# A two-layer attention and expert kernel on one core: the order of all steps rewritten, the head's transposes split, three semaphores more

## The chip, the core and the metric

One core of one Trainium2 chip. The metric is the device time of one execution in microseconds (us), the median of repeated runs.

## The reference, cut to what matters

Four batches of 256 rows with 256 features, and 1601 memory tokens for each batch. All is float32.

```python
x = x + xattn0(layernorm(x), ctx, mask)
x = x + moe(layernorm(x), Wr, Wg, Wu, Wd)
x = x + xattn1(layernorm(x), W_qkv, W_o, ..., ctx, ctx, 54)
x = x + ffn(layernorm(x), w1, w2)
...
scores = scores - jnp.max(scores, axis=-1, keepdims=True)
thr = jax.lax.top_k(scores, clip_k)[0][..., -1:]
scores = jnp.where(scores < thr, -jnp.inf, scores)
att = jax.nn.softmax(scores, axis=-1)
...
sel = topk_idx == i
w_i = jnp.sum(topk_w * sel.astype(x.dtype), axis=-1, keepdims=True)
h = jax.nn.silu(x @ Wg[i]) * (x @ Wu[i])
output = output + w_i * (h @ Wd[i])
...
h = bitlinear(x, w1)
h = jax.nn.gelu(h, approximate=False)
return bitlinear(h, w2)
```

The second attention keeps only the 54 largest of 1601 scores of each row. The expert layer sends each row to the two best of 8 experts. `bitlinear` rounds activations to 8 bits and weights to -1, 0, 1.

## The kernel before, in words

The 1024 rows are eight row tiles of 128, numbered 0 to 7; two tiles make one batch. There are four stages for a tile: the first attention, the expert layer, the second attention and the last feed-forward layer. The expert layer works on two groups, group 0 of tiles 0 to 3 and group 1 of tiles 4 to 7. In each group the rows are routed (`router`, `rank`, `pos`), scattered by expert to a buffer in memory (`scat`, POOL), and read back (`xgl`, SP) as 15 expert tiles of 128 rows, each of which belongs to one expert. An expert tile is transposed (`xgT`), multiplied with its expert's weights (`GU`, line L1026, then `down`, L1036) and stored (`yst`, SP). Then each row tile gathers its two results (`gat`, POOL, L613) and adds them (`upd`, DVE, L1267).

The second attention of a tile normalizes (`norm.3`, L1144), transposes (`xT.3`, L925), makes the query (`qT`, L1052) and the scores in four key chunks of 402, 400, 400 and 399 columns (`s3`, L943), each copied by ScalarE into a row (`s3e`, L769). DVE then finds the threshold. It folds the row into pairwise larger and smaller halves (`pairH` L1300, `pairL` L1302), takes the eight largest of a half (`maxH` L1309, `maxL` L1316) and strikes them out (`repH` L1321, `repL` L1326), seven times for the larger half and four for the smaller, merges both lists (`merge`, `thr`) and cuts the row at the threshold (`cut`, L1345). PE transposes the cut row (`pT`, L957), multiplies with the values (`pvm`, L974) and the output weights (`wo`), and `x3` (L1361) adds the result. The last layer follows (`xabs` L1393, `xmul`, `q4`, `up` L1076, `gelu`, `gabs` L1418, `h4T` L1087, `dn`, `fin` L1440). The first attention uses the same lines on PE, with `s1` for the scores.

Which engine does what, and in what order, is written out by hand in one text, `ORDER`, of 1455 names such as `s3.2.1` (scores of tile 2, key chunk 1). Every engine walks through the whole list and issues the steps that are its own, so each engine runs its steps in this order and waits, step by step, for semaphores that other steps count up. What a buffer holds and when it is free follows from the same list:

```python
T_BY, T_USE = ring("xT", "pT", "xgT", "q4", "h4T", "h4U")
```

numbers the users of the two transpose banks in the order of the list. Weight loads of an expert tile (`wg` and `wd`, SP, L543 and L550) need the tile's expert number, which DVE leaves in `tile_e`; SP reads it into a register when the `wg` step of the tile comes (L537). At the head, step `warm` runs ten transposes of the identity (L929) before the first real transpose. For the last two tiles, 6 and 7 (`TAIL`), the steps `cent`, `xmul` and `gmul` run on DVE, for tiles 0 to 5 on ScalarE.

Of the kernel before, what the change touches and what calls it, by code (L numbers as in the profile page):

```python
# [78 lines left out]
pT.1.0.1 ldk.1.1.2 ldk.3.0.1 xTe.1.1 max1.1 exp1.1 pvm.1.0.0 var.1.2 rstd.1.2 pTe.1.0.1 s1.2.0 mask.1 pT.1.0.2
pTe.1.0.2 pvm.1.0.1 s1.2.2 pT.1.0.3 s1e.2.0 wload.1 r1.0 pTe.1.0.3 pvm.1.0.2 norm.1.2 s1e.2.2 pT.1.1.0 s1.2.3 pT.1.1.1  # L80
pvm.1.0.3 x1.0 pTe.1.1.0 s1e.2.3 s1.2.1 pTe.1.1.1 rstd.1.3 s1e.2.1 s1.3.1 pvm.1.1.0 max1.2 exp1.2 pT.1.1.2 s1.3.2
pTe.1.1.2 pT.1.1.3 wqa.1 ldk.1.2.2 s1e.3.1 s1e.3.2 ldk.1.2.1 pvm.1.1.1 pT.1.2.0 pvm.1.1.2 ldv.1.1.0 pTe.1.1.3
pvm.1.1.3 pTe.1.2.0 s1.3.0 x1.1 s1.3.3 s1e.3.0 ldv.1.1.1 pT.1.2.1 stats.2.0 aggr.2.0 wqs.1 s1e.3.3 ldk.1.2.3 xT.1.2
xTe.1.2 pvm.1.2.0 pTe.1.2.1 wqb.1 mask.2 ldk.1.2.0 ldv.1.1.2 pT.1.2.2 ldv.1.1.3 zero ldv.3.0.1 pT.1.2.3 s1.4.1
pTe.1.2.3 var.2.0 max1.3 rstd.2.0 s1.4.2 exp1.3 wload.2 r1.1 pTe.1.2.2 pvm.1.2.1 s1e.4.1 pvm.1.2.2 s1e.4.2 norm.2.0
pT.1.3.0 pTe.1.3.0 pvm.1.2.3 pT.1.3.1 pTe.1.3.1 s1.4.0 pT.1.3.2 s1e.4.0 s1.4.3 x1.2 pvm.1.3.0 s1e.4.3 pTe.1.3.2 max1.4
pT.1.3.3 pTe.1.3.3 xT.2.0 pvm.1.3.1 ldv.1.2.0 wqa.2 coef_e exp1.4 ldk.3.0.3 pvm.1.3.2 ldv.1.2.1 pvm.1.3.3 s1.5.3 x1.3
s1.5.1 xTe.2.0 ldv.3.0.3 ldv.3.0.0 norm.1.3 pT.1.4.0 ldk.3.0.0 ldv.1.2.3 stats.2.1 s1e.5.3 s1.5.0 pTe.1.4.0 ldk.1.3.3
router.0 pT.1.4.1 pTe.1.4.1 ldv.1.2.2 ldk.3.0.2 ldk.1.3.1 aggr.2.1 s1e.5.1 var.2.1 rstd.2.1 norm.2.1 rt1.0 xT.2.1
s1e.5.0 xTe.2.1 s1.5.2 ldk.1.3.0 router.1 rt1.1 xT.1.3 pvm.1.4.0 rank.0 s1e.5.2 max1.5 xTe.1.3 s1.6.3 pos.0 pvm.1.4.1  # L90
mask.3 exp1.5 pT.1.4.2 ldk.1.3.2 pTe.1.4.2 pT.1.4.3 s1e.6.3 wg.0.0 pTe.1.4.3 scat.0.0 wd.0.0 scat.2.0 s1.6.0 pT.1.5.0
pTe.1.5.0 r1.2 pvm.1.4.2 scat.2.1 wg.0.1 pT.1.5.1 scat.1.0 pTe.1.5.1 wd.0.1 pvm.1.4.3 pT.1.5.2 wg.0.2 scat.3.0 s1.6.1
wqs.2 x1.4 pvm.1.5.0 scat.0.1 pT.1.5.3 pvm.1.5.1 pTe.1.5.2 s1e.6.1 scat.1.1 pvm.1.5.2 s1e.6.0 wd.0.2 s1.7.1 s1.6.2
s1e.7.1 pTe.1.5.3 scat.3.1 xgl.0.0 xgl.0.1 xgT.0.0 pvm.1.5.3 xgl.0.3 wqb.2 xgT.0.1 egap.0 x1.5 xgTe.0.0 xgl.0.2 GU.0.0
xgTe.0.1 rt2.0 xgT.0.3 silu.0.0 mul.0.0 ldv.1.3.1 xgTe.0.3 ldv.1.3.0 xgT.0.2 s1e.6.2 GU.0.1 silu.0.1 xgTe.0.2 mul.0.1
stats.2.2 down.0.0 GU.0.2 xgl.0.5 aggr.2.2 xgl.0.4 ye.0.0 xgT.0.4 wg.0.3 wd.0.3 down.0.1 GU.0.3 max1.6 silu.0.2 ye.0.1
mul.0.2 wg.0.4 silu.0.3 xgl.0.6 yst.0.0 wd.0.4 wg.0.5 down.0.2 wd.0.5 xgTe.0.4 s1.7.3 GU.0.4 wg.0.6 s1e.7.3 ye.0.2
silu.0.4 xgT.0.5 yst.0.1 xgl.0.7 mul.0.3 xgTe.0.5 down.0.3 ye.0.3 xgT.0.6 GU.0.5 xgl.0.8 xgTe.0.6 mul.0.4 wd.0.6
silu.0.5 wg.0.7 down.0.4 xgT.0.7 yst.0.2 xgT.0.8 wd.0.7 var.2.2 mul.0.5 ye.0.4 GU.0.6 xgl.0.9 down.0.5 wg.0.8 xgTe.0.7
silu.0.6 exp1.6 s1.7.2 xgl.0.11 GU.0.7 yst.0.3 xgTe.0.8 mul.0.6 pT.1.6.0 xgT.0.9 ye.0.5 down.0.6 wd.0.8 silu.0.7  # L100
yst.0.4 ye.0.6 mul.0.7 xgTe.0.9 pTe.1.6.0 xgl.0.10 GU.0.8 xgT.0.11 pT.1.6.1 wg.0.9 silu.0.8 down.0.7 wd.0.9 ye.0.7
wg.0.10 xgl.0.12 yst.0.6 xgTe.0.11 mul.0.8 GU.0.9 s1.7.0 xgT.0.10 s1e.7.2 s1e.7.0 silu.0.9 mul.0.9 down.0.8 pTe.1.6.1
yst.0.5 egap.1 xgTe.0.10 wd.0.10 max1.7 xgl.0.14 wg.0.11 rstd.2.2 pT.1.6.2 ye.0.8 GU.0.10 exp1.7 silu.0.10 down.0.9
xgl.0.13 pTe.1.6.2 wd.0.11 GU.0.11 ye.0.9 mul.0.10 yst.0.7 xgT.0.12 silu.0.11 wg.0.12 norm.2.2 wd.0.12 wg.0.13
down.0.10 yst.0.8 xgTe.0.12 xT.2.2 xgT.0.13 GU.0.12 wd.0.13 wg.0.14 ye.0.10 xTe.2.2 xgTe.0.13 mul.0.11 xgT.0.14
yst.0.9 silu.0.12 mul.0.12 down.0.11 xgTe.0.14 rt2.1 ldv.1.3.3 GU.0.13 ye.0.11 silu.0.13 down.0.12 wd.0.14 coef
mul.0.13 r1.3 GU.0.14 ye.0.12 down.0.13 silu.0.14 mul.0.14 pT.1.6.3 yst.0.10 ye.0.13 pT.1.7.0 down.0.14 yst.0.11
ldv.1.3.2 yst.0.12 ye.0.14 pvm.1.6.0 pvm.1.6.1 pTe.1.6.3 pvm.1.6.2 yst.0.13 yst.0.14 gat.1.0 gat.1.1 gat.0.0 gat.0.1
# [1360 lines left out]
```

## Time and profile before

| | |
|---|---|
| median of 3 runs | 409.37 us (408.64 to 410.01) |
| the profiled execution | 410.86 us |
| its span | 409.1 us |
| PE busy | 356.7 us (87%), 2124 matmuls |
| DVE busy | 286.0 us (70%), 698 instructions |
| ScalarE (ACT) busy | 188.4 us (46%) |
| mean granted clock of PE | 0.958 |
| moved by DMA | 76.41 MB, mean 187 GB/s |

The span is the time between the first and the last instruction that the profiler saw on the core; the time of the execution contains it. An engine's busy time is a sum over stages that are limited by different engines. PE, DVE, ACT, POOL and SP are the matrix, vector, scalar, general and transfer-issuing engines; SPq is SP's queue of transfers, PEld PE's weight loads.

### The profile page before, as it was taken

What the parts mean: (1) busy time and instruction counts of PE and PEld (TensorE: products, weight loads), DVE (VectorE), ACT (ScalarE), POOL (GpSimd) and SP (SyncE); (2) the same over time, 40 slices, a digit from 0 to 9 for tenths busy, and PEclk for the clock granted to TensorE, in tenths of its full rate; (3) what the DMA queues carried; (4) which work ended last, traced back from release to release, by engine and by line L of the source; (5) the groups of instructions that cost most, each with busy time, mean ns of one, the idle gap of its engine ahead of it and who ended that gap; (6) DMA issues with size and microseconds to landing.
All of it is one profiled execution on the core that took longest, in us unless ns stands there. A gap on an engine that the chain in (4) does not pass through costs nothing.

```text
span 409.1 us, 6797 instructions
## 1 busy us (share of the span) xinstructions
PE 356.7 (87%) x2124; PEld 284.2 (69%) x2124; DVE 286.0 (70%) x698; ACT 188.4 (46%) x355; POOL 70.7 (17%) x151
## 2 busy tenths in 40 slices
PE   4999999999999999788989998878986496668994
PEld 3576867778888888555868997755864365646873
DVE  2613543626312216799997999597999999999955
ACT  1354344522357623233438655414546354743492
POOL 3010000070000007271222211542000012000010
PEclk9999999999999999999999999969998889686999
...
GB/s 234 282 223 102 244 351 305 290 295 188 291 316 279 261 182 108 97 232 215 271 275 242 329 287 241 211 144 10 171 106 195 6 39 34 16 249 0 73 26 53
DMA packets 70811, 76.41 MB, mean 187 GB/s; under 512 B 5356, under 2 KB 69496, under 8 KB 70776
## 3 DMA queue, kind: packets, MB, share of 16 engines
...
q14 instruction: 17, 0.14, 0.1%
...
## 4 chain that ended last, share of the span: by engine, by line
PE 46%; DVE 25%; DMA 9%; issue 9%; SPq 5%; POOL 3%; ACT 2%; ACTq 0%; POOLq 0%; DVEq 0%
PE S L943 12%; PE A L970 9%; PE GU L1026 9%; DVE cand_h L1309 4%; PE O L1036 4%; DVE fold L1321 4%; PE T L957 3%; DVE cand_l L1316 3%; PE A L974 3%; DMA xg<-xs 3%; DMA wg_ring<-Wu 2%; DMA yg<-ys,idx_u 2%; DVE fold L1326 2%; SPq L543 2%; DVE row L1345 2%
## 5 line engine op out<-in xcount | busy, mean ns | idle before, releaser
L1026 PEld LDWEIGHTS GU<-xgT,wg_ring 128*128 128x128 f32 x480 | 56.7, 192 | 6.6 <-issue 5.0
L1026 PE MATMUL GU<-xgT,wg_ring 128*128 128x128 f32 x480 | 59.1, 277 | 2.4 <-DMA wg_ring<-Wu 1.5
L693 ACT ACTIVATE pT<-T 128x512 f32<-128x512 f32 (+1 forms) x64 | 32.4, 513 | 49.7 <-PE T L957 44.1
L974 PEld LDWEIGHTS A<-pT,v_sb 128*128 128x128 f32 (+1 forms) x416 | 51.0, 198 | 5.3 <-issue 2.6
L974 PE MATMUL A<-pT,v_sb 128*128 128x128 f32 (+1 forms) x416 | 52.8, 282 | 2.0 <-DMA v_sb<-ctx 1.3
L1309 DVE MAX8 cand_h<-fold 128x8 f32<-128x801 f32 x56 | 54.4, 981 | 0.1
L943 PE MATMUL S<-k_sb,qT 128*128 128x400 f32 (+2 forms) x128 | 49.5, 526 | 4.0 <-ACT row L769 1.7
L943 PE MATMUL S<-k_sb,xT 128*128 128x400 f32 (+2 forms) x128 | 48.7, 518 | 0.8 <-ACT xT L678 0.8
L970 PE MATMUL A<-v_sb,pT 128*128 128x256 f32 (+1 forms) x208 | 48.6, 380 | 0.2 <-ACT pT L693 0.2
L1321 DVE MATCH_REPLACE8 fold<-cand_h,fold 128x801 f32<-128x801 f32 x48 | 46.8, 977 | 0.0
L957 PE MATMUL T<-ident,row 128*128 128x128 f32 (+1 forms) x208 | 34.0, 285 | 12.9 <-ACT pT L693 7.6
L1155 DVE CUSTOM_DVE_ANT_0 row<-S,mask_add 128x400 f32<-128x400 f32 (+2 forms) x32 | 18.0, 570 | 36.3 <-PE S L943 24.1
L970 PEld LDWEIGHTS A<-v_sb,pT 128*128 128x128 f32 (+1 forms) x208 | 38.2, 190 | 6.5 <-issue 0.9
L957 PEld LDWEIGHTS T<-ident,row 128*128 128x128 f32 (+1 forms) x208 | 26.3, 147 | 18.7 <-ACT pT L693 8.5
L943 PEld LDWEIGHTS S<-k_sb,qT 128*128 128x128 f32 x128 | 24.1, 200 | 20.3 <-issue 3.4
L943 PEld LDWEIGHTS S<-k_sb,xT 128*128 128x128 f32 x128 | 24.1, 197 | 15.4 <-issue 1.9
L1036 PE MATMUL O<-wd_ring,hid 128*128 128x256 f32 x120 | 31.3, 383 | 0.8 <-ACT y_sb L721 0.5
L1316 DVE MAX8 cand_l<-fold 128x8 f32<-128x801 f32 x32 | 31.5, 983 | 0.0
L592 POOL TENSOR_TENSOR rstd<-var_eps,minus_half 128x2 f32<-128x2 f32 (+1 forms) x16 | 10.2, 639 | 104.2 <-DVE var_eps L1129 104.2
L707 ACT ACTIVATE hid<-GU 128x256 f32<-128x256 f32 x30 | 11.5, 384 | 34.5 <-PE GU L1026 34.4
L769 ACT ACTIVATE row<-S 128x400 f32<-128x400 f32 (+2 forms) x32 | 16.0, 504 | 24.2 <-PE S L943 24.2
L613 POOL DMA_INDIRECT yg<-ys,idx_u x16 | 16.7, 1043 | 49.5 <-DMA ys<-y_sb 45.2
...
## 6 DMA issues: line engine op xcount, KB each, us to landing
v_sb<-ctx SPq DMA_DIRECT2D x36, 512.0 KB, 5.0
...
k_sb<-ctxT SPq DMA_DIRECT2D x16, 400.0 KB, 5.2
...
```

The lines of the kernel that those rows point to most:

```text
L613: pool.indirect_dma_start(yg[:, i % NYG, :], None, ys[g][:, :], bass.IndirectOffsetOnAxis(ap=idx_u[:, t, r:r + 1], axis=0)) \
L693: act.activation(pT[0:r, i % NPT, :, :].rearrange("p a s -> p (a s)")[:, 0:w], t_bank("pT", *key)[0:r, 0:w], ACT.Copy).then_inc(pTe_done, 1)
L943: mm = pe.matmul(s_bank(*step)[:, 0:w], lhs[:, k, :], k_sb[:, l // 2, c, k, 0:w], start=k == 0, stop=k == KC - 1)
L957: mm = pe.transpose(t_bank(*step)[0:r, a * P:(a + 1) * P], src[:, m * P:m * P + r], ident[:, :])
L970: mm = pe.matmul(A_bank[:, 0:D], pT[0:r, j, a, :], v[0:r, a, :], start=m == 0, stop=m == NMC - 1)
L974: mm = pe.matmul(A_bank[:, o * P:(o + 1) * P], v[0:r, a, o * P:(o + 1) * P], pT[0:r, j, a, :], start=m == 0 and o == 0, stop=m == NMC - 1 ...
L1026: mm = pe.matmul(gu_bank(*key)[:, a * F + f * P:a * F + (f + 1) * P], wg_ring[:, w % NWG, a, k, f * P:(f + 1) * P], cols[:, k, :], start=k ...
L1036: mm = pe.matmul(O_bank[:, 0:D], hid[:, i % NHID, f, :], wd_ring[:, w % NWD, f, :], start=f == 0, stop=f == F // P - 1)
L1155: dve.tensor_tensor_reduce(out=row1[:, t % 2, c0:c0 + w], in0=s_bank("s1", t, c)[:, 0:w], in1=mask_add[:, c0:c0 + w], scale=1.0, scalar=BE ...
L1309: dve.max(cand_h[:, t % 2, 8 * r:8 * r + 8], fold[:, t % 2, 0:HALF]).then_inc(maxH_done, 1)
L1316: dve.max(cand_l[:, t % 2, 1 + 8 * r:9 + 8 * r], fold[:, t % 2, HALF:RW]).then_inc(maxL_done, 1)
L1321: dve.match_replace(part, cand_h[:, t % 2, 8 * r:8 * r + 8], part, BELOW_ALL).then_inc(repH_done, 1)
```

## The change

The text `ORDER` is written anew: the same 1455 steps in another order, and one step `warm.1` more. `WARM` goes from 10 to 5, so `warm.0` and `warm.1` together still make ten transposes; they now write a transpose bank and wait for it to be free (`t_free`), as other users of these banks do. Expert tiles are worked in another order, in group 0 as 1, 0, 4, 2, 3, 6, 9, 7, 8, 5, 10, 11, 13, 14, 12, in group 1 as 2, 1, 0, 4, 3, 7, 6, 5, 9, 8, 12, 13, 10, 11, 14, and the weight loads of different expert tiles are mixed. SP reads an expert number whenever the tile of a `wg` or `wd` step is another than that of the one before it, 57 times in the new list, once for each of the 30 tiles in the old one. `cent`, `xmul` and `gmul` of tiles 6 and 7 count on semaphores of their own.

```diff
-WARM = 10
+WARM = 5
...
-ldx.0 stats.1.0 aggr.1.0 var.1.0 rstd.1.0 norm.1.0 warm.0 xT.1.0 xTe.1.0 ldx.2 ldk.1.0.3 ldk.1.0.1 s1.0.1 ldk.1.0.2
...
+ldx.0 ldx.1 ldk.1.0.1 ldk.1.0.2 ldk.1.0.3 ldx.2 ldk.1.0.0 stats.1.0 fixed aggr.1.0 var.1.0 stats.1.1 rstd.1.0 norm.1.0
+aggr.1.1 warm.0 warm.1 xT.1.0 var.1.1 rstd.1.1 ldx.3 xTe.1.0 ldv.1.0.1 mask.0 ldv.1.0.0 s1.0.2 ldv.1.0.3 ldv.1.0.2
...
+SIDE = {side: {step: i + 1 for op in ("cent", "xmul", "gmul")
+               for i, step in enumerate(s for s in STEPS if s[0] == op and (s[1] in TAIL) == side)} for side in (False, True)}
...
+_next = 0
+for _step in STEPS:
+    if _step[0] == "warm":
+        T_USE[_step] = min(_next, len(T_BY) - 1)
+    elif _step in T_USE:
+        _next += 1
...
+        def side(op, t):
+
+            done = {"cent": (cent_done, cent2_done), "xmul": (xmul_done, xmul2_done), "gmul": (gmul_done, gmul2_done)}[op]
+            return done[t in TAIL], SIDE[t in TAIL][op, t]
...
+            chosen = {}
+
+            def expert_of(g, j):
+
+                if (g, j) not in chosen:
+                    chosen.clear()
+                    sp.wait_ge(tile_done, n("pos", g))
+                    chosen[g, j] = sp.value_load(tile_e[0:1, g, j:j + 1], min_val=0, max_val=E - 1)
+                return bass.ds(chosen[g, j], 1)
...
+                    expert = expert_of(g, j)
                     if op == "wg":
-                        if g < NG:
-                            sp.wait_ge(tile_done, n("pos", g))
-                            expert = sp.value_load(tile_e[0:1, g, j:j + 1], min_val=0, max_val=E - 1)
...
                 elif op == "warm":
+                    t_free(step)
                     for _ in range(WARM):
-                        pe.transpose(GU_bank[0][:, 0:P], ident[:, :], ident[:, :])
+                        pe.transpose(t_bank(*step)[:, 0:P], ident[:, :], ident[:, :])
...
-                    pe.wait_ge(xmul_done, n("xmul", t))
+                    pe.wait_ge(*side("xmul", t))
...
-                       .then_inc(cent_done, 1)
+                       .then_inc(cent2_done, 1)
```

Three places in the program show what moved. Lines of PE and DVE are 24 higher in the changed kernel. The first is PE, from the routing of group 1 to its first expert products. `S` rows are score steps (four matmuls in the trace, two here), `O<-xT,wq_sb` a query, `T<-ident,xg` the transpose of scattered rows, `GU` the first expert product. Before:

```order
L943 MATMUL S1<-k_sb,qT 128x399 x2
L943 MATMUL S0<-k_sb,qT 128x400 x2
L1052 MATMUL O<-xT,wq_sb 128x128 x4
L943 MATMUL S1<-k_sb,qT 128x402 x2
L943 MATMUL S0<-k_sb,qT 128x400 x2
L1052 MATMUL O<-xT,wq_sb 128x128 x4
L943 MATMUL S1<-k_sb,qT 128x399 x2
L943 MATMUL S0<-k_sb,qT 128x402 x2
L943 MATMUL S1<-k_sb,qT 128x400 x2
L943 MATMUL S0<-k_sb,qT 128x399 x2
L1005 MATMUL T1<-ident,xg 128x128 x2
L1005 MATMUL T0<-ident,xg 128x128 x2
```

And now:

```order
L967 MATMUL S0<-k_sb,qT 128x400 x2
L967 MATMUL S1<-k_sb,qT 128x399 x2
L948 MATMUL T0<-ident,xn 128x128 x2
L1076 MATMUL O<-xT,wq_sb 128x128 x4
L967 MATMUL S0<-k_sb,qT 128x400 x2
L967 MATMUL S1<-k_sb,qT 128x399 x2
L967 MATMUL S0<-k_sb,qT 128x400 x2
L967 MATMUL S1<-k_sb,qT 128x402 x2
L1029 MATMUL T1<-ident,xg 128x128 x2
L1029 MATMUL T0<-ident,xg 128x128 x2
L1050 MATMUL GU1<-xgT,wg_ring 128x128 x8
```

Of the thirteen score steps that were ahead of the first `GU` (these eight, three more behind the routing and two ahead of it) five now come later, with the queries of tiles 2 and 3: the eight that are left are these six and two ahead of the routing.

The second place is DVE, from the normalization of group 1's last tiles for the router (`xn2`) to the copy of the last logits, with which the routing begins. `x_res<-yg,w_top` rows are the updates that take up what was gathered, `bn`, `mv` and `var_eps` statistics for the second attention. Before:

```order
L1144 TENSOR_SCALAR xn2<-x_res,mv,rstd 128x256 x2
L1267 SCALAR_TENSOR_TENSOR x_res<-yg,w_top,x_res 128x256 x2
L1117 BN_STATS bn<-x_res 128x6
L1207 TENSOR_SCALAR egap1<-egap 128x2
L1208 RECIPROCAL w_top<-egap1 128x2
L1209 TENSOR_TENSOR w_top<-egap,w_top 128x2
L1267 SCALAR_TENSOR_TENSOR x_res<-yg,w_top,x_res 128x256
L1117 BN_STATS bn<-x_res 128x6
L1123 BN_AGGR mv<-bn 128x2 x2
L1129 TENSOR_SCALAR var_eps<-mv 128x1
L1182 COPY logits<-O 128x16
```

And now:

```order
L1141 BN_STATS bn<-x_res 128x6
L1153 TENSOR_SCALAR var_eps<-mv 128x2
L1147 BN_AGGR mv<-bn 128x2
L1168 TENSOR_SCALAR xn2<-x_res,mv,rstd 128x256 x2
L1153 TENSOR_SCALAR var_eps<-mv 128x1
L1206 COPY logits<-O 128x16
```

Updates, statistics and weights of tiles 2 and 3 have left this place; between the normalization and the copy one row is left.

The third place is DVE again, from the second of tile 4's two updates to tile 4's normalization (the last row); the first update stands two rows ahead of the first row here, with one `repL` between, in both. Before:

```order
L1267 SCALAR_TENSOR_TENSOR x_res<-yg,w_top,x_res 128x256
L1309 MAX cand_h<-fold 128x8
L1267 SCALAR_TENSOR_TENSOR x_res<-yg,w_top,x_res 128x256
L1117 BN_STATS bn<-x_res 128x6
L1267 SCALAR_TENSOR_TENSOR x_res<-yg,w_top,x_res 128x256
L1123 BN_AGGR mv<-bn 128x2
L1117 BN_STATS bn<-x_res 128x6
L1129 TENSOR_SCALAR var_eps<-mv 128x1
L1361 SCALAR_TENSOR_TENSOR x_res,sum4<-O,r3,x_res 128x256
L1123 BN_AGGR mv<-bn 128x2
L1393 TENSOR_REDUCE xabs<-xn4 128x1
L1144 TENSOR_SCALAR xn<-x_res,mv,rstd 128x256
```

And now:

```order
L1291 SCALAR_TENSOR_TENSOR x_res<-yg,w_top,x_res 128x256
L1379 RECIPROCAL r3<-sum3 128x1
L1141 BN_STATS bn<-x_res 128x6
L1147 BN_AGGR mv<-bn 128x2
L1379 RECIPROCAL r3<-sum3 128x1
L1153 TENSOR_SCALAR var_eps<-mv 128x1
L1340 MAX cand_l<-fold 128x8
L1168 TENSOR_SCALAR xn<-x_res,mv,rstd 128x256
```

Two updates of tile 5, statistics of tile 5, the addition `x3.1` and the maximum `xabs.0` have left this place, two reciprocals have come, and in place of a `maxH` there is a `maxL`.

## Rows read from the trace of the kernel before

**Rows 1.** Page: busy times, then DMA issues (out<-in, count, KB each, us to landing).

```profile
PE 356.7 (87%) x2124; PEld 284.2 (69%) x2124; DVE 286.0 (70%) x698; ACT 188.4 (46%) x355; POOL 70.7 (17%) x151
...
v_sb<-ctx SPq DMA_DIRECT2D x36, 512.0 KB, 5.0
...
k_sb<-ctxT SPq DMA_DIRECT2D x16, 400.0 KB, 5.2
```

**Rows 2.** Stretches: us, busy us by engine, PE's clock, DMA share, GB/s.

```profile
97.00:150.00 53.00, 51.51 (x368) 46.07 (x367) 16.14 (x53) 27.26 (x59) 0.72 (x1) 1.00 0.87 275
...
176.00:193.00 17.00, 14.79 (x58) 8.45 (x56) 16.90 (x26) 5.70 (x13) 7.56 (x8) 1.00 0.81 259
193.00:254.00 61.00, 57.28 (x415) 51.23 (x415) 57.99 (x94) 33.03 (x78) 12.59 (x18) 1.00 0.89 276
...
264.00:281.00 17.00, 13.38 (x52) 9.31 (x52) 14.75 (x38) 5.05 (x13) 6.47 (x9) 0.80 0.36 105
281.00:369.00 88.00, 64.60 (x390) 49.76 (x390) 88.00 (x166) 46.71 (x78) 7.86 (x22) 0.88 0.31 96
```

**Rows 3.** Timeline of DVE: start, us, line, operation [idle before <-releaser].

```profile
167.59 0.88 DVE L1267 SCALAR_TENSOR_TENSOR x_res<-yg,w_top,x_res 128x256 f32<-128x256 f32 x2 [1.37 <-DMA yg<-ys,idx_u]
...
170.46 0.16 DVE L1182 COPY logits<-O 128x16 f32<-128x16 f32 x1
...
175.80 0.99 DVE L1302 TENSOR_TENSOR fold<-row 128x801 f32<-128x801 f32 x1
...
263.63 0.48 DVE L1267 SCALAR_TENSOR_TENSOR x_res<-yg,w_top,x_res 128x256 f32<-128x256 f32 x1 [3.06 <-DMA yg<-ys,idx_u]
...
268.89 0.40 DVE L1144 TENSOR_SCALAR xn<-x_res,mv,rstd 128x256 f32<-128x256 f32 x1
...
280.81 1.00 DVE L1300 TENSOR_TENSOR fold<-row 128x801 f32<-128x801 f32 x1 [2.18 <-ACT row L769]
...
380.74 0.75 DVE L1345 SCALAR_TENSOR_TENSOR row<-row,thr 128x512 f32<-128x512 f32 x1
...
383.82 1.21 DVE L1418 TENSOR_REDUCE gabs<-gel 128x1 f32<-128x1024 f32 x1
```

**Rows 4.** Chain of waits, 227 to 262 us: start us, us, what.

```profile
230.34 0.27 SPq L537
...
231.06 0.38 SPq L543
...
252.70 1.15 PE O L1036 x4
...
258.41 0.43 POOL yg L613
```

**Rows 5.** Timeline of PE: start, us, line, operation.

```profile
168.19 0.95 PE L984 MATMUL O<-wr_sb,xT 128*128 128x8 f32 x8
...
176.84 2.85 PE L943 MATMUL S<-k_sb,qT 128*128 128x399 f32 x8
179.53 1.05 PE L1052 MATMUL O<-xT,wq_sb 128*128 128x128 f32 x8
...
192.17 0.88 PE L1005 MATMUL T<-ident,xg 128*128 128x128 f32 x4 [0.42 <-DMA xg<-xs]
...
269.44 0.66 PE L925 MATMUL T<-ident,xn 128*128 128x128 f32 x2 [2.52 <-DVE xn L1144]
...
273.37 6.87 PE L943 MATMUL S<-k_sb,qT 128*128 128x400 f32 x16
...
390.06 0.61 PE L1087 MATMUL T<-ident_h,gel 128*128 128x128 f16 x8
```

**Rows 6.** Waits of SP's queue: us in total, times, longest us.

```profile
SPq L531 <- ACT y_sb L721: 12.5, 9, 3.6
```

**Rows 7.** Timeline of POOL: the last of group 1's eight scatter calls.

```profile
184.73 0.96 POOL L602 DMA_INDIRECT xs<-xn,idx_u  x1 [0.30 <-issue]
```

**Rows 8.** Timeline of SP's queue: reads of the scattered rows.

```profile
189.93 3.53 SPq L526 DMA_DIRECT2D xg<-xs  x5
```

More of the change, by code:

```diff
@@ L79 @@
[L79 to L108, printed above, removed]
@@ new lines @@
+s1e.7.1 exp1.6 max1.7 xgT.0.5 var.2.2 GU.0.8 rstd.2.2 wg.0.10 xgTe.0.5 pT.1.6.0 yst.0.3 GU.0.5 pTe.1.6.0 xgl.0.11
+xgl.0.13 ye.0.9 yst.0.9 wg.0.11 pvm.1.6.0 silu.0.5 silu.0.8 mul.0.5 norm.2.2 wg.0.13 xgT.0.10 mul.0.8 down.0.7
+xgTe.0.10 pT.1.6.2 wd.0.8 GU.0.10 pTe.1.6.2 ye.0.7 yst.0.7 yst.0.6 xgT.0.13 silu.0.10 xgT.0.11 xgl.0.14 down.0.5
+xgTe.0.13 mul.0.10 xgTe.0.11 wd.0.11 GU.0.11 wg.0.14 pvm.1.6.2 xgl.0.12 ye.0.5 silu.0.11 yst.0.5 mul.0.11 wd.0.10
+down.0.8 exp1.7 pT.1.6.1 wg.0.12 GU.0.13 pTe.1.6.1 ldv.3.0.1 ye.0.8 xgT.0.12 wd.0.14 xgT.0.14 down.0.11 xgTe.0.14
@@ new lines @@
+s3.2.2 wg.1.8 exp3.0 repH.1.5 GU.1.5 s3e.2.2 wd.1.9 cut.0.0 s3e.2.0 ye.1.3 xTe.3.3 GU.1.9 wg.1.12 maxH.1.6 pairH.2
+pT.3.0.0 wd.1.7 upc.1.9 down.1.6 upc.1.5 maxH.2.0 pTe.3.0.0 xgT.1.8 yst.1.4 pvm.3.0.0 repL.1.2 xgTe.1.8 yst.1.3 ye.1.6
+repH.2.0 qT.3 ldv.3.0.2 silu.1.5 maxH.2.1 silu.1.9 wg.1.13 mul.1.5 GU.1.8 qTe.3 maxL.1.3 mul.1.9 pairL.2 wd.1.5 s3.3.0
+repH.2.1 yst.1.6 rc3.0 down.1.9 merge.1 maxH.2.2 xgT.1.12 thr.1 wd.1.12 s3.3.2 maxL.2.0 xgTe.1.12 ye.1.9 repH.2.2
+wg.1.10 down.1.7 repL.2.0 exp3.1 xgT.1.13 GU.1.12 maxH.2.3 yst.1.9 xgl.1.10 s3e.3.2 maxL.2.1 wd.1.8 s3e.3.0 pT.3.0.1
@@ new lines @@
+egap.2 s3.3.3 cut.1.0 pTe.3.0.1 xgl.1.14 upc.1.8 xgTe.1.13 upc.1.12 s3.3.1 s3e.3.3 repH.2.3 ye.1.7 yst.1.7 pvm.3.0.1
+rt2.3 wg.1.11 s3e.3.1 repL.2.1 pairH.3 xgT.1.10 silu.1.8 ldv.3.1.0 down.1.5 mul.1.8 maxH.2.4 ldk.3.2.2 GU.1.13
+xgl.1.11 silu.1.12 pairL.3 ye.1.5 wd.1.13 mul.1.12 maxH.3.0 pT.3.0.2 yst.1.5 down.1.12 ldv.3.2.1 repH.3.0 pTe.3.0.2
+wg.1.14 silu.1.13 pvm.3.0.2 upc.1.13 repH.2.4 ye.1.12 mul.1.13 xgTe.1.10 maxH.2.5 wd.1.11 down.1.8 maxL.2.2 GU.1.10
+ye.1.8 maxH.3.1 yst.1.8 yst.1.12 repH.3.1 wd.1.10 pT.3.0.3 down.1.13 pTe.3.0.3 repL.2.2 xgT.1.11 pvm.3.0.3 xgTe.1.11
@@ L178 @@
+h4e.5 up.7.1 gmx.6 up.7.0 ginv.6 gdeq.6 gelu.7.0 gmul.6 dn.5 gelu.7.1 gabs.7.0 h4T.6 h4U.6 gabs.7.1 h4e.6 fin.5
+store.4 gmx.7 store.5 h4d.6 gdeq.7 ginv.7 dn.6 gmul.7 h4T.7 fin.6 h4U.7 h4e.7 h4d.7 store.6 dn.7 fin.7 store.7
 """
@@ L406, in two_layers @@
             sem(k) for k in ("h4U_done", "h4d_done", "gabs_done", "gmx_done", "ginv_done", "gdeq_done", "wdeq_done"))
+        cent2_done, xmul2_done, gmul2_done = (sem(k) for k in ("cent2_done", "xmul2_done", "gmul2_done"))
         block = es.enter_context(nc.Block())
@@ L541, in _ @@
                         for a, w in enumerate((Wg, Wu)):
-                            which = w[bass.ds(expert, 1), :, :] if g < NG else w[j:j + 1, :, :]
+                            which = w[expert, :, :]
                             sp.dma_start(wg_ring[:, i % NWG, a, :, :], which.rearrange("one (k p) f -> p (one k) f", p=P)) \
@@ L548, in _ @@
                             sp.wait_ge(down_done, n("down", *WD_BY[i - NWD][1:]))
-                        which = Wd[bass.ds(expert, 1), :, :] if g < NG else Wd[j:j + 1, :, :]
+                        which = Wd[expert, :, :]
                         sp.dma_start(wd_ring[:, i % NWD, :, :], which.rearrange("one (k p) f -> p (one k) f", p=P)) \
```

164 lines of the change are left out of this document (88 added, 76 removed).

## The prediction, before the changed kernel ran

> **What bounds the kernel now.** I began with the busy table and the stretches. PE is busy 87% of the span [rows 1], but that is an average over stages with different limits. In the stretches [rows 2] PE is full from 97 to 150 us (51.51 of 53.00), so order alone gains nothing there. From 281 to 369 us DVE is full (88.00 of 88.00): that is the selection of the 54 largest scores of tiles 4 to 7. Between the two lies the second group of expert tiles, 193 to 254 us, where PE works 57.28 of 61.00 us and DVE 57.99.
>
> Next the DVE timeline [rows 3], to see where the long DVE stretch begins and ends. Tile 0's first fold is at 175.80 us. DVE then pauses among others 3.06 us before 263.63 us, for the first gather of group 1's outputs, and 2.18 us before 280.81 us, for tile 4's scores. The last cut begins at 380.74 us, 99.93 us after tile 4's first fold. So **the start of tile 4's first fold sets the end**: whatever moves 280.81 us moves the end by as much, unless the last 28 us change.
>
> What sets 280.81 us is read from the chain of waits [rows 4]: the last `down` product of group 1 runs from 252.70 us for 1.15 us, its rows are stored and land, and the gathers start at 258.41 us. Then the first update runs at 263.63 us and tile 4 is normalized at 268.89 us [rows 3]; query and scores follow on PE, the scores from 273.37 us for 6.87 us [rows 5]. From the first update to the fold it is 17.2 us. So the end hangs on the end of group 1's expert tiles on PE, and that on their start, 192.17 us, when the first scattered rows arrive [rows 5].
>
> **The change part by part.** *Semaphores, the split head, the lookup of the expert.* The new semaphores count the same steps apart by engine; no wait is added or gone, so 0. The ten transposes at the head stay ten. A tile's expert number is now looked up on SP 57 times in place of 30, as weight loads of different tiles alternate: 15 more in group 0, 12 more in group 1. A lookup begins with a load of 0.27 us, and 0.72 us later the weight transfer is issued (230.34 and 231.06 us) [rows 4]: 10.8 us more SP time in group 0. Over both groups SP waited 12.5 us for output rows to be ready [rows 6], which the new lookups eat first. Where they don't, a late weight stops PE. I take 0, with -1 (the new order of loads may help) and +3 as ends.
>
> *Work moved behind the first GU of group 1.* The main term. Before, PE has thirteen of the sixteen score steps of tiles 0 to 3 done ahead of that GU; now eight, and query products and transposes of tiles 2 and 3 come later too. Two score steps take 2.69 us (176.84 to 179.53), so five take 6.7; two query products at 1.05 us and two transposes at half of 0.66 us (that one ran at the lower clock) [rows 5] make 2.1 + 0.7. Together 9.5 us go into the stage of 61.00 us that has 3.72 free [rows 2]. If they fill all that is free, the stage grows by 5.8 us, if nothing, by 9.5. More work between two expert tiles covers waits for transfers, so I take 6.5, near the lower end. The transfers bear it: three key chunks of 400 KB and two value blocks of 512 KB [rows 1] more fall into this stage, 2.2 MB, 8 us at its 276 GB/s, against the 0.11 of 61 us that are free (6.7 us) and the 6.5 us by which it grows.
>
> *Start of group 1.* The routing that scatters its rows waits on DVE. Before, two updates that wait for a gather until 167.59 us and their statistics stand ahead of the last copy of logits, which runs at 170.46 us; now one tiny step does, and the copy can follow its product, which ends at 168.19 + 0.95 = 169.14 us [rows 3, 5]. So the routing comes 1.3 us earlier, and with it the eight scatter calls on POOL, the last of which ends at 184.73 + 0.96 = 185.69 us [rows 7], and SP's read of the scattered rows, issued at 189.93 us when they had landed [rows 8]. I take -1.3. Ends: 0, if PE brings the product later, and -4, if the rows also land sooner.
>
> *From the first update to tile 4's fold.* On DVE, before, twelve steps lie between that update and tile 4's normalization, 5.26 us in all [rows 3]; now eight. Two selection passes stay; two updates, a statistic and three short steps leave, two tiny ones come. By count about 2 us; the inverse root on POOL, with five gathers ahead of it in both, keeps part. I take -1.5, with 0 and -3 as ends. The -3 holds if PE's clock does not fall: tile 4's scores took 6.87 us where four steps at 1.35 are 5.4 [rows 5].
>
> *What DVE does meanwhile.* Fourteen short steps and five selection passes more stand ahead of the first update. At some 0.35 us (an estimate between the 0.16 and 0.48 of such steps) and 1.0 us (a fold) [rows 3] that is 9.9 us more to do by then, but the update can't run before its gather lands, and if DVE keeps up, it only fills a wait: 0 by itself.
>
> *Selection of tiles 4 to 7.* 142 steps now, 144 before, without one final addition and three tiny ones: -0.5, ends -1 and +2 (a stall in a stretch that had none).
>
> *The last 28 us.* Transposes of 0.61 us and up products, put at a query's 1.05 us, now stand behind the last output projection, a gain; a maximum of 1.21 us goes ahead of one of the last cuts [rows 3, 5], and an addition (0.48, like the update at 263.63) and another maximum ahead of tile 7's scaling, a loss. These lie beside waits; I take 0 between -1.7 and +2.9, the sums of either kind.
>
> **Sum:** 0 + 6.5 - 1.3 - 1.5 - 0.5 + 0 = +3.2 us. The profiled execution took 410.86 us, 1.8 us around its span of 409.1, and lies 1.5 above the median of three runs, 409.37; the difference goes onto the median: **412.6 us**. The forecast's own range is 410.8 to 417.
>
> **The clock, weighed.** The granted clock was 1.00 (2.4 GHz) from 176 to 254 us; from 264 to 281 us it averaged 0.80, part of it at 1.2 GHz, with PE idle 2.52 us before 269.44 [rows 2, 5]. In the new order tile 1's normalization stands on DVE behind two folds, two maxima and an update of tile 0, four passes of 1 us [rows 3] and a short one, and PE has little else there: it will pause some 4 us before tile 1's scores, and again before group 1. If the clock falls as it did at 264 us, the scores fit into the wait for the scattered rows anyway, and the first expert tiles take longer: (1 - 0.80) x 17.00 = 3.4 us at most, about 2 taken. The Trainium skill, TensorE: Matmul & The Clock Gate, section "What's actually happening", says that the throttled clock is the default state and activity releases it; by that rule the result would be 414.6 us in place of 412.6, and rows 5 agree in that a pause came before the slow scores. I keep the fall as a rival.
>
> **The rivals.**
> *Group 1 starts much sooner (faster).* From the last scatter call's end, 185.69 us, to the read of the rows it took 4.2 us, while four key chunks, 1.6 MB, were under way and the DMA share was 0.81 [rows 2, 7, 8]. The new order moves three chunks behind. If the rows then land in half the time, the start moves by -4; the stage grows by its least, 5.8; the path behind gains 3, as the clock stays; the selection 1: -2.2, **407.2 us**. For it: the chunks do leave. Against: later stages would have to take all of the least values. It decides if the first GU of group 1 begins before 189.5 us. Chance 0.24.
> *The two balance (no change).* -2.5 at the start, +5.8, -2.5 behind, -0.5: 409.7 us. Chance 0.16.
> *SP becomes the bound in group 0.* The lookups hold back weights while PE is full: +3 on the forecast, 415.6 us. For it: PE has 1.5 us to spare in 53. Chance 0.10.
> *The clock falls before group 1.* 414.6 us. Chance 0.08.
> *The forecast* keeps 0.42. That the order is not the one executed can't be: each engine runs its list as written.
>
> **How the numbers follow.** 0.3% of the time, 1.2 us, is about what a measurement of this kernel can tell from no change. Slower: 0.42 + 0.10 + 0.08 = 0.60; same 0.16; faster 0.24. The range reaches from 405.5, well below the faster case, to 417.5, over the dearest rival and over the forecast with the upper ends of one or two terms; some 0.08 is left out below and 0.1 above.
>
> **What would show it.** Right: PE idle for several us between about 172 and 191 us; the first GU of group 1 near 191.8 us; from there to its last `down` 66 to 69 us, not 61; the first update of tile 4 near 268.8 us, DVE waiting 5 us or more for it; tile 4's first fold at 283 to 286 us and the last cut 99 to 100 us later. Wrong: that fold before 281 us, or the last `down` of group 1 over by 255 us; then the moved work was hidden. A first GU of group 1 later than 195 us would speak for SP or the clock, and the granted clock there tells which. If the fold comes at 284 us and the end is still below 410, the last 28 us were mis-sized.

## The result and the profile after

The changed kernel is slower: 419.56 us median of 4 runs (417.33 to 422.02) against 409.0 us (406.9 to 410.01) for the kernel before, a ratio of 1.0266 (95% interval 1.022 to 1.0312), some 10.9 us. The forecast was 412.6 us and the range ended at 417.5. The direction was right; the size was not, and, as the experiments show, the reason that carried the forecast was not the one that cost the time. In what follows the ratios leave out executions that ran over 1.5% longer than the quickest of their kernel, while a median counts all of them.

The page of the changed kernel, its span and its first busy line:

```profile
span 415.6 us, 6899 instructions
PE 357.8 (86%) x2120; PEld 286.5 (69%) x2124; DVE 288.5 (69%) x698; ACT 185.6 (45%) x353; POOL 68.4 (16%) x151
```

The profiled execution took 417.33 us, 2.2 below its kernel's median, and that of before 410.86, 1.9 above its own, so the two profiles differ by only 6.5 us. For the sums below I use two later profiles that lie at the medians of their kernels: the changed kernel again (e9, 418.20 us; median 418.29) and the changed code with the old order (e1, 408.42 us; median 408.11).

Stretches of the changed kernel, beside [rows 2] (us, busy us of PE, PEld, DVE, ACT, POOL, PE's granted clock, DMA share, GB/s):

```profile
97.00:150.00 53.00, 49.88 (x353) 44.81 (x353) 11.02 (x37) 25.32 (x53) 0.72 (x1) 1.00 0.91 269
...
163.00:176.00 13.00, 10.27 (x43) 6.76 (x41) 6.79 (x29) 2.12 (x5) 6.69 (x8) 0.87 0.20 59
176.00:193.00 17.00, 10.21 (x31) 6.08 (x31) 15.64 (x34) 4.37 (x8) 8.13 (x8) 0.70 0.59 201
193.00:254.00 61.00, 60.19 (x404) 51.20 (x403) 59.09 (x98) 33.40 (x75) 10.54 (x16) 1.00 0.84 263
254.00:264.00 10.00, 9.93 (x71) 8.81 (x70) 9.86 (x18) 4.97 (x16) 2.54 (x5) 1.00 0.78 253
```

Two of them in the kernel before:

```profile
163.00:176.00 13.00, 10.50 (x56) 7.07 (x55) 9.93 (x48) 4.22 (x10) 3.95 (x6) 1.00 0.27 92
...
254.00:264.00 10.00, 8.19 (x68) 7.60 (x66) 5.82 (x10) 5.30 (x9) 4.54 (x4) 1.00 0.63 199
```

Two things are new. In the stretch that was full before, 97 to 150 us, PE now leaves 3.12 us free in place of 1.49. And from 193 to 264 us DVE has hardly a rest (68.95 of 71.00 us busy), so the wait of 5 us that I had expected ahead of tile 4's first update is not there. DVE's timeline shows it, beside [rows 3] (tile 0's first fold, tile 4's first update, tile 4's first fold, the last tile's first cut):

```profile
179.98 1.00 DVE L1324 TENSOR_TENSOR fold<-row 128x801 f32<-128x801 f32 x1 [0.40 <-ACT row L792]
...
273.34 0.48 DVE L1291 SCALAR_TENSOR_TENSOR x_res<-yg,w_top,x_res 128x256 f32<-128x256 f32 x1 [0.73 <-DMA yg<-ys,idx_u]
...
287.56 0.99 DVE L1326 TENSOR_TENSOR fold<-row 128x801 f32<-128x801 f32 x1
...
386.65 0.75 DVE L1369 SCALAR_TENSOR_TENSOR row<-row,thr 128x512 f32<-128x512 f32 x1
```

The update waits 0.73 us, not 5. The first fold of tile 0 is 4.18 us later than before, tile 4's 6.75 us, the last tile's cut 5.91 us. PE's timeline between the first attention and group 1, and after it, beside [rows 5]:

```profile
169.29 3.01 PE L967 MATMUL S<-k_sb,qT 128*128 128x400 f32 x4 [0.72 <-ACT qT L781]
...
173.57 1.03 PE L1008 MATMUL O<-wr_sb,xT 128*128 128x8 f32 x8 [0.73 <-issue]
...
184.66 0.66 PE L948 MATMUL T<-ident,xn 128*128 128x128 f32 x2 [5.25 <-DVE xn L1168]
...
188.60 7.73 PE L967 MATMUL S<-k_sb,qT 128*128 128x400 f32 x16 [0.72 <-ACT qT L781]
...
281.37 5.62 PE L967 MATMUL S<-k_sb,qT 128*128 128x400 f32 x16 [0.27 <-ACT qT L781]
```

The pause of PE is where the prediction put it (5.25 us before 184.66), and the scores behind it run at the lower clock, 7.73 us for four steps in place of 5.4. The router's product, with which the routing of group 1 begins, starts at 173.57, not 168.19 us, so the routing is late, not early. Tile 4's scores, on the other hand, now find PE at full clock (5.62 us, 6.87 before).

The ends of some steps, from the traces, in us from the span's start. A `GU` row means the products of the first expert tile (e1: the old order in the changed code; e12: the old order up to the routing of group 1, then the new; e3: the reverse; e15: the old order with 60 lookups):

| end of | before | e1 | changed | e9 (changed) | e12 | e3 | e15 |
|---|---|---|---|---|---|---|---|
| first `GU` of group 0 | 99.9 | 100.0 | 100.8 | 101.0 | 100.5 | 102.2 | 100.8 |
| last `down` of group 0 | 149.9 | 149.2 | 155.7 | 156.0 | 149.9 | 155.6 | 154.1 |
| last value product, first attention | 162.9 | 162.2 | 165.8 | 166.0 | 162.9 | 167.1 | 167.2 |
| routing of group 1 (`pos.1`) | 175.0 | 173.3 | 179.2 | 180.0 | 174.4 | 178.8 | 178.2 |
| first fold of tile 0 | 176.8 | 175.2 | 181.0 | 181.8 | 176.2 | 185.4 | 180.0 |
| first `GU` of group 1 | 195.2 | 193.2 | 199.3 | 200.2 | 194.6 | 203.6 | 198.6 |
| last `down` of group 1 | 253.8 | 251.0 | 263.4 | 264.3 | 258.5 | 265.1 | 262.8 |
| first fold of tile 4 | 281.8 | 279.3 | 288.6 | 289.5 | 280.9 | 290.6 | 289.5 |
| first cut of tile 7 | 381.5 | 379.0 | 387.4 | 388.3 | 379.7 | 390.3 | 389.2 |
| last addition (`fin.7`) | 406.9 | 404.5 | 413.4 | 414.3 | 405.7 | 415.2 | 414.7 |

From e1 to e9 the 9.8 us come in three parts: 3.8 us up to the last value product of the first attention, 2.9 us more from there to the first fold of tile 0, and 3.1 us behind it.

### The profile page after: what moved, and what is told of

It reads as the page before. It is cut to its first block and busy times, and to the rows that moved or that the text cites. A ratio compares the mean times of both kernels' runs of the same rounds, so it can differ in the third digit from the quotient of the medians.

```text
span 415.6 us, 6899 instructions
## 1 busy us (share of the span) xinstructions
PE 357.8 (86%) x2120; PEld 286.5 (69%) x2124; DVE 288.5 (69%) x698; ACT 185.6 (45%) x353; POOL 68.4 (16%) x151
## 5 line engine op out<-in xcount | busy, mean ns | idle before, releaser
L998 PE MATMUL A<-pT,v_sb 128*128 128x128 f32 (+1 forms) x416 | 55.1, 289 | 6.1 <-ACT pT L716 4.8
L998 PEld LDWEIGHTS A<-pT,v_sb 128*128 128x128 f32 (+1 forms) x416 | 53.5, 205 | 9.8 <-issue 6.5
L1050 PE MATMUL GU<-xgT,wg_ring 128*128 128x128 f32 x480 | 58.2, 276 | 1.8 <-DVE hid L1270 1.3
L967 PE MATMUL S<-k_sb,qT 128*128 128x400 f32 (+2 forms) x128 | 50.4, 535 | 3.7 <-ACT qT L781 3.5
L1179 DVE CUSTOM_DVE_ANT_0 row<-S,mask_add 128x400 f32<-128x400 f32 (+2 forms) x32 | 17.9, 573 | 37.7 <-PE S L967 18.6
L1270 DVE TENSOR_TENSOR hid<-hid,GU 128x256 f32<-128x256 f32 x15 | 6.3, 420 | 36.9 <-ACT hid L730 36.9
```

The lines of the kernel that those rows point to most:

```text
L967: mm = pe.matmul(s_bank(*step)[:, 0:w], lhs[:, k, :], k_sb[:, l // 2, c, k, 0:w], start=k == 0, stop=k == KC - 1)
L998: mm = pe.matmul(A_bank[:, o * P:(o + 1) * P], v[0:r, a, o * P:(o + 1) * P], pT[0:r, j, a, :], start=m == 0 and o == 0, stop=m == NMC - 1 ...
L1050: mm = pe.matmul(gu_bank(*key)[:, a * F + f * P:a * F + (f + 1) * P], wg_ring[:, w % NWG, a, k, f * P:(f + 1) * P], cols[:, k, :], start=k ...
L1179: dve.tensor_tensor_reduce(out=row1[:, t % 2, c0:c0 + w], in0=s_bank("s1", t, c)[:, 0:w], in1=mask_add[:, c0:c0 + w], scale=1.0, scalar=BE ...
```

## The experiments

All ratios are to the kernel before on the same chip, with their 95% intervals. A kernel that is made of two orders takes all steps that stand in the one up to a named step, and then the steps that are left, in the sequence of the other.

**e1 to e4, which part of the order costs it.** The code is the changed kernel's in all four; only the text of the order differs:

```diff
-ORDER = new order
+ORDER = old order, warm.1 behind warm.0                                       (e1)
+ORDER = old order up to pos.1, then the new order                             (e2)
+ORDER = new order up to pos.1, then the old order                             (e3)
+ORDER = new order up to the last down of group 1, then the old order          (e4)
```

> The changed code with the old order: three semaphores more, ten head transposes in two steps on a transpose bank, and the lookup made whenever the tile of a weight load changes, which in the old order is 30 times as before. Theory 'the order costs it': within 1 us of the kernel before, first GU of group 1 within 0.5 us of 195.2 us from the trace's start. Rival 'the code costs it': a good part of the 10.6 us is here, 4 us or more slower.

Measured: 408.11 us, ratio 1.0022 (0.9983 to 1.006). The code costs nothing by itself.

> Old order up to the routing of group 1 (step pos.1), new order for all that is left. Theory 'three parts add up': in the profiles the new front costs 4.1 us (routing at 179.2 against 175.0 us), the new group-1 stage 5.4 us, and the rest gives 3.0 back; so with the old front the routing is back at 175 us, and the time is 4 us below the changed kernel's, that is 6 to 7 us above the kernel before in runs where the changed kernel is 10.6 above. Rival 'group 1 is bound by transfers, so its start does not count': the last down product of group 1 stays at 263 us and the time is the changed kernel's.

Measured: 408.6 us, 1.0016 (0.9987 to 1.0046). With the old front, that is all up to `pos.1`, the whole cost is gone, not 4 us of it. Theory and rival both miss: the costs of the parts don't add up. This kernel makes 42 lookups, and PE's clock falls in it too, in the 17 us ahead of group 1:

```profile
176.00:193.00 17.00, 7.89 (x30) 5.30 (x29) 16.69 (x25) 3.80 (x7) 7.31 (x9) 0.75 0.81 267
```

> New order up to the routing of group 1, old order for all that is left. Theory 'three parts add up': routing at 179 us, then a group-1 stage of 58.7 us as before and the old rest: 4 us above the kernel before. Rival 'the front is harmless, what DVE and PE do in group 1 makes up for it': within 1.5 us of the kernel before.

Measured: 417.67 us, 1.0219 (1.0167 to 1.0272), some 8.9 us. The new front alone, with its fifteen lookups more in group 0 (45 in all), costs nearly all. That is twice what the routing's delay in the profile had let expect. In e3's profile the routing ends where it does in the changed kernel (178.8 us), but the first fold and the first `GU` come 4.4 and 4.3 us later than there (185.4 and 203.6 us), with the old order's thirteen score steps ahead of group 1 again.

> New order up to the last down product of group 1, old order for the rest. Theory 'three parts add up': the last down product at 263 us as in the changed kernel, then 27.97 us to the end of tile 4's first fold as before, not 25.2, and the rest as before: 3 us slower than the changed kernel. Rival 'the new rest is what costs the 4 us that the one profile does not show': 2 us or more faster than the changed kernel.

Measured: 421.19 us, 1.0297 (1.0235 to 1.0359), 1.6 us above the changed kernel's 419.56 with intervals that overlap; the profile has 30.7 us from the last `down` to tile 4's first fold in place of 25.2. The theory is not contradicted, but not shown either: behind the new group-1 stage the new rest helps or costs nothing.

**e5, e7 and e8, other cuts.** e8 has 53 lookups, not the 57 that its expectation says.

```diff
-ORDER = new order
+ORDER = old order up to the last down of group 1, then the new order          (e5)
+ORDER = new order up to pos.0 (routing of group 0), then the old order        (e7)
+ORDER = old order up to GU.0.0 (first of group 0), then the new order         (e8)
```

> Old order up to the last down product of group 1, new order for the rest. Theory 'the front costs about 10 us, the new rest gives 2 to 3 back' (from e3_old_from_group1, e4_old_rest and the changed kernel): 2 to 3 us faster than the kernel before, tile 4's first fold 25 us after the last down product, not 28. Rival 'the new rest only helps behind the new group-1 stage': within 1 us of the kernel before.

Measured: 409.04 us, 1.0009 (0.9978 to 1.004). The rival: behind an old group-1 stage the new rest wins nothing.

> New order only up to the routing of group 0 (step pos.0), old order for all that is left. Theory 'the cost arises in group 0's expert stage, where PE work and late value blocks are mixed in': within 2 us of the kernel before. Rival 'the head and the first attention cost it (loads and scores in another order)': 5 us or more slower, with the first GU of group 0 after 102 us.

Measured: 410.15 us, 1.004 (1.0009 to 1.0071). The theory: what stands ahead of group 0's routing costs 1.6 us (0.4 to 2.9) of the 10.

> Old order up to the first GU product of group 0, new order for all that is left, 57 lookups. Theory 'the cost arises in group 0's expert stage': 6 us or more slower than the kernel before, last down product of group 0 at 153 us or later. Rival 'the head and the first attention cost it': within 2 us of the kernel before.

Measured: 425.95 us, 1.0464 (1.0421 to 1.0508), last `down` of group 0 at 164.2 us. The theory's side, though the two halves fit so badly that the size says little: the steps of the first attention that are left fall into the expert stage as well.

**e6, e12, e15, the lookups.** In e6 the changed kernel keeps each expert number once it is read, so 30 lookups; e12 is e2 (42 lookups) with the same edit; e15 is e1 with a lookup at every weight load, 60.

```diff
                 if (g, j) not in chosen:
-                    chosen.clear()
                     sp.wait_ge(tile_done, n("pos", g))
```

and for e15

```diff
-                if (g, j) not in chosen:
+                if True:
                     chosen.clear()
```

> The changed kernel, but each of the 30 tiles' expert numbers is looked up once and kept, not 57 times. Theory 'order of PE and late loads': within 1.5 us of the changed kernel, last down product of group 0 still near 155 us. Rival 'lookups on SP hold the weights and rows back': 3 us or more faster than the changed kernel, first GU of group 0 and last down product of group 0 earlier by 2 us or more.

Measured: 415.97 us, 1.0179 (1.0138 to 1.022); the changed kernel's own ratio was 1.0266 and, again in e9, 1.0244 (1.0173 to 1.0316). By that 2.7 to 3.6 us go with the lookups, with intervals that overlap. The result lies between theory and rival; in e6's profile the last `down` of group 0 ends at 154.9 us, 1.1 earlier than in e9, not 2.

> The changed kernel itself once more, beside the next three, for a profile of an execution near its median (the one read so far was the quickest of four) and for a ratio on the same chip. Expected: 2.2 to 3.1% slower than the kernel before, last down product of group 0 at 155 us, first GU of group 1 at 199 us or later.

Measured: 418.29 us, 1.0244; last `down` of group 0 at 156.0, first `GU` of group 1 at 200.2 us, as expected.

> As e2_old_front (old order up to the routing of group 1, new order behind), and each expert number looked up once. Theory 'lookups cost time in group 1 as well': 1.5 to 2 us faster than the kernel before. Rival 'SP has time to spare in group 1, only group 0 suffers': within 1 us of the kernel before.

Measured: 408.91 us, 1.0046 (1.0011 to 1.0081), e2 had 1.0016. Nearer the rival, though the time is 1.9 us above the kernel before, not within 1: without the twelve lookups more in group 1 nothing is won.

> As e1_code_old_order, but the expert number is looked up for every weight load, 60 times in place of 30; nothing is mixed or moved. Theory 'lookups on SP cost group 0 some 3 us': 2.5 to 4 us slower than the kernel before, last down product of group 0 at 152 us or later. Rival 'lookups cost only where loads are mixed': within 1 us of the kernel before.

Measured: 418.3 us, 1.0265 (1.0209 to 1.0321), 10.8 us: far more than the theory. Thirty lookups, and nothing else, make the old order as slow as the changed kernel, and the table's column e15 lies within 1.8 us of the changed kernel's in every line. The waits of SP's queue in group 0's expert stage show how (us in total, times, longest); first the kernel before, 100 to 149.9 us, then e15, 100 to 154 us, then the changed kernel again (e9), 101 to 156 us:

```profile
SPq L531 <- ACT y_sb L721: 4.9, 3, 2.4
SPq L550 <- PE O L1036: 2.8, 5, 1.0
SPq L525 <- PE T L1005: 1.1, 2, 0.8
```

```profile
SPq L555 <- ACT y_sb L743: 3.0, 3, 2.2
SPq L549 <- PE T L1028: 0.8, 1, 0.8
SPq L572 <- PE O L1059: 0.2, 1, 0.2
```

```profile
SPq L556 <- ACT y_sb L744: 3.2, 3, 2.3
```

Before, SP waited 8.8 of these 49.9 us (7.0 in e1, from 100 to 149 us). Fifteen lookups at 0.72 us [rows 4] want 10.8. With them 4.0 us of waits are left in e15 and 3.2 in e9. In e15 the stage ends 4.9 us later than in e1. In e9 it ends 6.8 us later, but 3.0 us of that is work of the first attention that now stands inside it: from the last `down` to the last value product it takes 10.1 us in e9 and 13.1 in e1. PE waits in that stage; in e15:

```profile
PE GU L1049 <- DVE hid L1269: 2.1, 2, 1.4
PE GU L1049 <- issue: 1.4, 3, 0.6
PE T L1028 <- DMA xg<-xs: 0.4, 1, 0.4
```

The five waits at `GU`, 3.5 us, are for weights, although the view names `hid` for two: by the landings in e15's trace each of these products starts 0.09 us after its weights have landed. The longest, 1.37 us, is that of expert tile 11, whose weights are issued at 134.90 and land at 138.75 us. In e9 only one product of group 0 starts so, after 0.86 us. That fits a smaller cost of the lookups in the new order.

**e10, e11, value products behind group 0.** In the new order two value products of tile 6 stand on PE ahead of group 0's last `down`; e10 puts them, with the steps that they hold up, behind it, and e11 also looks up once.

```diff
-... pvm.1.6.0 ... pvm.1.6.2 ... down.0.13 ye.0.13 pvm.1.6.1 ...
+... down.0.13 ye.0.13 pvm.1.6.0 pT.1.6.3 pTe.1.6.3 pvm.1.6.2 pvm.1.6.1 ...
```

> The changed kernel with eight steps moved: the first and third value products of tile 6 (3.4 us of PE) and the transposes that they hold up go behind the last down product of group 0, as in the old order. Theory 'the late end of group 0 holds back its gathers, and they the routing of group 1': last down product of group 0 at 152 us, not 155, routing (pos.1) 1 to 3 us earlier, time 1 to 3 us below the changed kernel's. Rival 'PE has to do this work anyway ahead of the routing': last down product earlier, routing and time as in the changed kernel.

Measured: 421.8 us, 1.033 (1.0257 to 1.0403), not faster. My theory of the late end of group 0 falls: in the profile the last `down` ends at 157.1 us, no earlier. PE now stands idle 6.0 us in that stage, 2.4 in e9: without this work it only waits.

> As e10_pv_behind_group0, and each expert number looked up once (30 lookups). Theory 'lookups cost 3 to 4 us': 3 to 4 us below e10_pv_behind_group0. Rival 'the difference between the changed kernel and e6_lookup_once was the spread of the runs': within 1.5 us of e10_pv_behind_group0.

Measured: 418.35 us, 1.0276 (1.0214 to 1.0338), 3.45 us below e10 by the medians, 2.2 by the ratios, whose intervals overlap. That is the theory's direction, but between theory and rival in size.

**e13, is DVE the bound from tile 0's first fold on?** From that fold to the first cut of tile 7 it takes 203.5 to 204.7 us in before, e1, e2 and e12, and 206.4 in the changed kernel; that had made me think so. e13 is the kernel before with

```diff
+                        for _ in range(5 if t == 0 else 0):
+                            link(dve.tensor_tensor(f[:, 0:HALF], row[:, 0:HALF], row[:, HALF:RW], ALU.max))
                         dve.tensor_tensor(f[:, 0:HALF], row[:, 0:HALF], row[:, HALF:RW], ALU.max).then_inc(pairH_done, 1)
```

> The kernel before, with tile 0's upper fold done five times more (the same result), 5 us more of DVE work right behind the routing of group 1; PE, SP and POOL as before. Theory 'DVE is the bound from tile 0's first fold on, and what is put ahead of or into it is paid at the end': 3.5 to 5 us slower. Rival 'the end of group 1's expert tiles on PE sets the end' (the prediction's): DVE's waits before tile 4's first fold, 9.4 us in all, take it in, less than 1.5 us slower.

Measured: 410.33 us, 1.0061 (1.0013 to 1.0109), 2.5 us (0.5 to 4.5): between both, so nothing is decided. In the old order DVE's pauses take in about half of such a delay.

**e14, e16 to e18, the scores ahead of the routing.** In the new order two score steps of tile 0 stand ahead of the last router step or ahead of `rank.1`, and PE runs one of them at the lower clock (3.01 us at 169.29). e14 moves the first, e17 both; e16 and e18 are the same with 30 lookups.

```diff
-s3.0.1 ... xT.2.3 ... router.3 s3.0.0 ... rank.1 s3.0.2
+xT.2.3 ... router.3 s3.0.1 s3.0.0 ... rank.1 s3.0.2          (e14)
+xT.2.3 ... router.3 rt1.3 rank.1 s3.0.1 s3e.0.1 s3.0.0 s3e.0.0 s3.0.2    (e17)
```

> The changed kernel with one step moved on PE: the first score step of tile 0 goes behind the last router step, not ahead of the transposes that feed it. Theory 'this step, at half the clock after PE's pause, holds the routing back': routing (pos.1) 1.5 to 2.7 us earlier and 1.5 to 2.7 us off the time. Rival 'the routing waits for something else by then': routing and time within 1 us of the changed kernel.

Measured: 421.72 us, 1.028 (1.0207 to 1.0353), no gain: the scores then ran at the lower clock between router and rank (5.70 us for two steps, 4.39 in e16), and the routing ended at 183.3 us.

> As e14_router_first, and each expert number looked up once. Theory 'lookups and the early score step add up': 4 to 6 us below the changed kernel, 4 to 6 us above the kernel before. Rival 'what is won ahead of group 1 is lost behind': within 2 us of the changed kernel.

Measured: 418.95 us, 1.0263 (1.0209 to 1.0317), as slow as the changed kernel, which is the rival. It is 2.8 us below e14 by the medians, but only 0.7 by the ratios, so this pair shows no cost of the lookups that is clear of the noise.

> The changed kernel with both early score steps of tile 0 moved on PE behind the rank step of group 1's routing. Theory 'score steps at the low clock hold the routing back': from the last value product of the first attention to pos.1 8 to 9 us, as in the old order (11.1), not 14.0 as in the changed kernel; time 2 to 4 us below the changed kernel's, if the first fold follows the routing. Rival 'the first fold waits for these scores, whatever the routing does': first fold and time as in the changed kernel within 1 us.

Measured: 422.89 us, 1.039 (1.0338 to 1.0442). From the last value product to `pos.1` it took 12.4 us, 1.6 less than in e9, but the first fold came at 186.5 us, 4.6 later, for it waits for these scores. Slower even than the rival had it.

> As e17_rank_first, and each expert number looked up once. Theory 'lookups cost 3 us in the new order': 2.5 to 3.5 us below e17_rank_first, 3 to 5 us above the kernel before. Rival 'whatever is won ahead of group 1 is lost behind': within 1 us of the changed kernel.

Measured: 419.47 us, 1.0296 (1.0256 to 1.0337), 3.4 us below e17 by the medians, 3.8 by the ratios: the theory in its first half, not in its second, for it is 12 us above the kernel before. By the ratios the 27 lookups cost 2.7 (e6 against e9), 2.2, 0.7 and 3.8 us in the new order; the sign is the same in all four pairs, but only the last is clear of the noise by itself.

None of these kernels beats the kernel before.

## Why the prediction was right or wrong

Two steps failed above all. The start of group 1 was put at -1.3 us, and what lies ahead of it had no other term in the sum, but the new order up to `pos.1` is what costs the time: e2 without it is as fast as before, e3 with it alone 8.9 us slower. And the later end of group 1's stage was taken to move the end by as much, which e2 and e12 refute. That the direction came out right was luck: the term of +6.5, which alone made the forecast slower, is not what costs the time.

**The lookups, taken at 0 (ends -1 and +3).** Wrong, though nearly inside its ends for the new order. There they cost 0.7 to 3.8 us in four pairs of kernels that differ in nothing else, and 10.8 us in the old order. The step that failed: I set 10.8 us of new SP time against 12.5 us of waits that came from both groups, and let it eat those first. In the stage itself there were 8.8 us of waits, less than what came on top. The rival "SP becomes the bound in group 0" had this mechanism and was given 0.10; its price of 3 us is within what the new order shows, only it stood on a forecast that lacked the next point. That lookups in group 1 win nothing when they are left out (e12 against e2) holds for the new order's group 1 alone: in e15 that stage is 6.4 us longer as well (64.2 us against 57.8 in e1).

**The start of group 1, -1.3 (ends 0 and -4).** Wrong in sign: 7.0 us later from e1 to e9, 4.1 between the first two profiles. I read two updates less ahead of the logits on DVE and took that for the whole chain. But the routing also waits for the first attention's last value product, which ends 3.8 us later, and from there to `pos.1` it takes 14.0 us in e9 and 11.1 in e1. The steps between now stand nearly alone on PE, which pauses and falls to the lower clock for a part of them (0.87 from 163 to 176 us above, 1.00 before).

**The work behind the first `GU`, +6.5.** Right in size, wrong in what it means. From the end of the first `GU` to that of the last `down` of group 1 it is 64.1 us in e9 and 57.8 in e1, 6.3 more. But e12 has the same stage (63.9 us) behind the old front, and there the first fold of tile 4 ends at 280.9 us and the time is only 0.5% above the kernel before's: from the last `down` to that fold it takes 22.3 us in place of 28.4. So the premise fails that whatever moves group 1's end moves the end; the later end is given back behind it. The chain of waits was that of the old order, and the change made another. That 6.5 lies so near 6.3 is of no help to the forecast.

**From the first update to tile 4's fold, -1.5 (ends 0 and -3).** From the end of that update to the end of the fold it is 15.55 us in e9 and 18.18 in e1, -2.6, near the lower end, for the reason given there: PE's clock did not fall, tile 4's scores took 5.62 us in place of 6.87 [rows 5].

**DVE meanwhile, 0, "if DVE keeps up".** It doesn't keep up. From the start of tile 0's first fold to tile 4's first update DVE is busy 89.1 us in e9 and 80.5 in e1, so 8.6 us more, near the 9.9 that I had counted; but e1 has only 6.0 us of idle time there. The work that moved behind the first fold fills the pauses (59.09 us busy of 61.00, 9.86 of 10.00 above, 5.82 before), and from the first fold to the last tile's cut it takes 206.5 us in e9 and 203.9 in e1: +2.6.

**Selection and the last 28 us, -0.5 and 0.** Near: from tile 4's first fold to the last tile's cut it took 98.8 us in e9 and 99.7 in e1; behind that 26.0 and 25.4.

**The clock.** It fell where I said, to 0.70 from 176 to 193 us, behind a pause of 5.25 us. The Trainium skill (TensorE: Matmul & The Clock Gate, section "What's actually happening") says that activity releases the throttle; that row agrees. As a rival for the cost the fall ahead of group 1 fails: in e2 the clock has 0.75 in that stretch and PE is busy 7.89 of 17.00 us, and the kernel is as fast as before. From the end of tile 0's first fold to that of the first `GU` it takes 18.0 us in e1, 17.9 in e2 and 18.3 in e9.

**In sum:** +9.8 us are 3.8 up to the end of the first attention, 2.9 to the first fold and 3.1 behind it, where the forecast had the whole of its delay in group 1's stage. That the new order ahead of `pos.1` is the cause is shown by e2, e3 and e12. That a part of it is lookups on SP is shown by e18 against e17 (3.8 us), and the three other pairs (0.7 to 2.7 us) fit it. About 7 us (5.6 to 9.0) remain that belong to the new front without its lookups (e6, 1.0179). For these I have an account from rows (PE's pauses in group 0's stage and behind the first attention, with the lower clock, and fuller DVE behind), but each single step that I moved to test it (e10, e14, e17) made it no better, so no one step is shown to carry them. One profile narrows it: in e16, without the extra lookups, the last value product ends at 163.2 us, only 0.9 behind e1, but `pos.1` ends at 178.2, 4.9 behind. Nothing points to late key or value blocks: from 8 to 166 us no wait of PE in the changed kernel is put down to one. Which steps carry these 7 us stays open.
